# Small scale and variance instructions moved from VectorE to GpSimd, with new instruction orders, in a five-stage decoder

**Trace summary.** The page is one execution under the profiler, slowest core; times in us unless marked ns, Lnnn a source line. Parts: engine busy times, 40 slices in busy tenths (PEclk is TensorE's granted clock), DMA queues, the critical chain, the costliest instruction groups (busy, mean ns, idle before and its releaser), DMA issues.

```text
span 732.8 us, 20477 instructions
## 1 busy us (share of the span) xinstructions
PE 620.9 (85%) x7396; PEld 369.6 (50%) x7396; DVE 573.9 (78%) x1631; ACT 499.7 (68%) x1229; POOL 286.6 (39%) x472
## 2 busy tenths in 40 slices
PE   1688898675778879889999998799999999999985
PEld 0355565443455657544544444455455545545653
DVE  5589887898899996778877785777677677667895
ACT  3679899777688746367878876476667666666531
POOL 2224444576498767755655411111111111101110
PEclk9999999967799999899999999999999999999998
DMA  6875955211111001344445424334435336320111
GB/s 220 148 171 130 245 83 90 69 47 37 37 45 47 22 12 9 65 74 74 79 80 83 90 48 98 63 73 88 63 68 89 67 72 87 65 50 12 37 37 36
DMA packets 162308, 55.18 MB, mean 75 GB/s; under 512 B 148448, under 2 KB 160032, under 8 KB 161952
## 3 DMA queue, kind: packets, MB, share of 16 engines
q1 hardware_dynamic: 162208, 53.88, 36.9%
HBM read 16.89 MB, written 5.24 MB: 30 GB/s over the span
## 4 chain that ended last, share of the span: by engine, by line
PE 40%; DVE 18%; SPq 11%; DMA 10%; issue 8%; POOL 8%; ACT 5%; DVEq 0%; ACTq 0%; POOLq 0%
DMA l_kT<-l_k_stack 4%; SPq L1103 4%; DMA l1x_kT<-k_stack 3%; SPq L1100 3%; PE bank L996 3%; PE bank L1327 2%; PE bank L1275 2%; DVE mix_num_den L1539 2%; PE bank L971 2%; DMA l1a_kT<-k_stack 2%; POOL mix_hidden_parts L1488 2%; DVE l1a_neg_max L883 2%; PE bank L958 2%; PE bank L1855 2%; PE bank L1017 2%
## 5 line engine op out<-in xcount | busy, mean ns | idle before, releaser
L1230 ACT ACTIVATE l1x_probs<-bank 128x512 f32<-128x512 f32 x192 | 106.1, 595 | 51.7 <-PE bank L1304 40.5
L1175 DVE TENSOR_REDUCE l1x_neg_max<-bank 128x2 f16<-128x448 f32 (+1 forms) x192 | 116.4, 634 | 31.1 <-PE bank L1282 29.1
L883 DVE TENSOR_REDUCE l1a_neg_max<-bank 128x4 f16<-128x512 f32 x128 | 83.1, 678 | 22.3 <-PE bank L971 20.8
L931 ACT ACTIVATE l1a_probs<-bank 128x512 f32<-128x512 f32 x128 | 69.3, 593 | 19.0 <-PE bank L985 18.9
L1675 PE MATMUL bank<-mix_xT_parts,w_ternary 128*128 128x256 f16 x384 | 49.3, 278 | 12.7 <-DVE mix_hidden L1557 11.5
L564 DVE TENSOR_REDUCE l_neg_max<-bank 128x4 f16<-128x512 f32 x64 | 42.0, 668 | 11.8 <-PE bank L694 11.8
L1122 POOL TENSOR_TENSOR l1x_rstd<-l1x_var_eps,minus_half 128x1 f32<-128x1 f32 x16 | 8.8, 550 | 105.1 <-DVE l1x_var_eps L1151 105.1
L1127 POOL TENSOR_TENSOR q_stack<-l1x_q_sum,q_stack 128x512 f16<-128x512 f32 x16 | 18.5, 1159 | 77.5 <-ACT q_stack L1222 77.5
L1675 PEld LDWEIGHTS bank<-mix_xT_parts,w_ternary 128*128 128x128 f16 x384 | 36.9, 99 | 23.1 <-DVE mix_hidden L1557 14.2
L1488 POOL TENSOR_TENSOR mix_hidden_parts<-mix_hidden,mix_hidden_parts 128x256 f16<-128x256 f32 x48 | 35.3, 747 | 19.2 <-ACT mix_hidden_parts L1620 19.2
L637 ACT ACTIVATE l_probs<-bank 128x512 f32<-128x512 f32 x64 | 35.5, 617 | 3.5 <-PE bank L717 3.2
(11 more groups left out here) (265 smaller groups left out, 1805.5 us busy)
## 6 DMA issues: line engine op xcount, KB each, us to landing
ctx_projected<-mix_ctx_projected SPq DMA_DIRECT2D x16, 192.0 KB, 1.9
l1x_ctx_projected<-ctx_projected SPq DMA_DIRECT2D x16, 160.0 KB, 2.5
x_residual<-x_in SPq DMA_DIRECT2D x4, 512.0 KB, 4.6
mix_ctx_in<-ctx_in SPq DMA_DIRECT2D x16, 128.0 KB, 2.2
out_dram<-moe_out SPq DMA_DIRECT2D x16, 128.0 KB, 1.7
w_f<-w_in SPq DMA_DIRECT2D x2, 704.0 KB, 8.5
w_attn_f<-w_l_in SPq DMA_DIRECT2D x1, 1024.0 KB, 6.5
q_stack<-q_begin_in SPq DMA_DIRECT2D x1, 1024.0 KB, 5.5
```

Of the source, the lines that this page charges most:

```text
L883: dve.tensor_reduce(mm[:, 16 * j + 4 * s:16 * j + 4 * s + 4], b_s[c % 3][:].rearrange("p (r k) -> p r k", k=P), AX.X, ALU.max, negate=True ...
L931: act.activation(prob[:, c, :], b_st[c % 2][:], ACT.Exp).then_inc(s_exp, 1)
L1175: dve.tensor_reduce(mm[:, first:first + count], scores, AX.X, ALU.max, negate=True).then_inc(s_max, 1)
L1230: act.activation(prob[:, c, :], b_st[c % 2][:], ACT.Exp).then_inc(s_exp, 1)
```

**Timings so far.**

| | before |
|---|---|
| time, median of 3 | 727.1 us |
| time of the profiled execution | 734.63 us |
| its span in the profile | 732.8 us |
| TensorE matmul (PE) busy | 620.9 us (85%) |
| VectorE (DVE) busy | 573.9 us (78%) |
| ScalarE (ACT) busy | 499.7 us (68%) |
| GpSimd (POOL) busy | 286.6 us (39%) |
| mean granted TensorE clock | 0.963 |

**Task.**

```python
def layernorm(x): return (x - mean(x)) / sqrt(var(x) + 1e-5)
# stage l0: causal attention, 16 heads of 16, ternary weights, activations quantised per token to 8 bits
sx = 127 / clip(max(abs(x)), 1e-5); xq = round(x * sx) / sx      # then xq @ wq.T; again for the output
# stage mix: WKV scan over time of k = layernorm(x), v = ctx; then sigmoid(x @ w1) * (x @ w2) @ w3, ternary
# stage l1a: causal attention with rotary embedding, 32 heads of 8, 8 key heads
# stage l1x: windowed attention over x and ctx, 32 heads of 8, ALiBi bias
# stage moe: base matmul + low-rank experts, the 2 best of 6 by a softmax gate
```

**Patch.** Three instructions of l0 go from VectorE to GpSimd: the sum var + eps (in piece F1c), the three scales of the projections (F8s) and the scale of the output (T3s). In mix the sum var + eps of both norms goes too, as one instruction for a pair of blocks in place of one per block. Semaphore counts follow. The lists ORDERS, and PACE and TIMES behind them, are replaced for all five stages. The diff, cut to its core:

```diff
     ("l0", "sp"): order("""
         G-2"""),
     ("l0", "pool"): order("""
-        F8c.0-1 F8c.1-1 F1c+2"""),
+        F8c.0-1 F8c.1-1 F8s F1c+2 T3s-5"""),
     ("l0", "dve"): order("""
-        F3d F1+2 F8b.0-1 T5-6 F8b.1-1 F1b+2 S.0-2 T1-5 S.1-2 T1b-5 F8s T3-5 F1c+2 T3b-5 F3b+1 T3c-5 S.2-2 F3c+1 S.3-2
-        T3s-5"""),
+        F8b.0-1 F8b.1-1 T5-6 F1+2 S.0-2 T1-5 F1b+2 S.1-2 T1b-5 F3b+1 T3-5 F3c+1 T3b-5 F3d+1 T3c-5 S.2-2 S.3-2"""),
     ("l0", "act"): order("""
-        T4-6 F8v-1 F3f ST.0-3 ST.1-3 F5 F3+1 OE-4 ST.2-3 ST.3-3 F8a.0 T3d-5 T3e-5 F8a.1 F3e+1 M-2"""),
+        F3e M-3 T4-6 F3f F8v-1 ST.0-3 ST.1-3 F5 F3+1 OE-4 ST.2-3 ST.3-3 F8a.0 T3d-5 F8a.1 T3e-5"""),
     ("l0", "pe"): order("""
-        T4-6 M-3 ST.0-3 T5-6 S.0-2 F5 T1-5 ST.1-3 F7 S.1-2 PV-3"""),
+        PV-4 M-3 T4-6 ST.0-3 T5-6 S.0-2 F5 T1-5 ST.1-3 F7 S.1-2"""),
...
     ("mix", "pool"): order("""
-        W5.1 HB.3-4 G1-2 W7.0 HB.4-4 HB.5-4 W7.1 HB.0-3 W1+3 HB.1-3 W5.0+1 HB.2-3"""),
+        W7.0 W7.1 HB.5-4 W1+3 HB.0-3 W5.0+1 HB.1-3 HB.2-3 W5.1+1 HB.3-3 G1-1 HB.4-3"""),
     ("mix", "dve"): order("""
-        G1.1-2 G3-3 W10.0-1 HA.4-4 W1.1+3 HA.5-4 W10.1-1 W1.0+4 W11.0-1 HA.0-3 W8.0 HA.1-3 W9.0 W8.1 W4.0+1 W11.1-1
-        HA.2-3 G1.0-1 D-5 W9.1 HA.3-3 W4.1+1"""),
+        G3-3 HA.3-4 G1.1-2 HA.4-4 W10.0-1 HA.5-4 W10.1-1 W11.0-1 W1.0+4 HA.0-3 D-5 W8.0 W8.1 HA.1-3 W4.0+1 W11.1-1
+        W9.0 HA.2-3 W9.1 W4.1+1 W1.1+4 G1.0-1"""),
     ("mix", "act"): order("""
-        HA.4-4 HB.2-4 K.0 W6.0 HB.3-4 HA.5-4 W6.1 HB.4-4 K.1 HB.5-4 HA.0-3 G2.0-2 W2.1+1 G2.1-2 HA.1-3 W3.0+1 W2.0+2
-        HB.0-3 HB.1-3 HA.2-3 W3.1+1 G3-2 HA.3-3"""),
+        W6.0 HB.3-4 HA.5-4 W6.1 K.1 HB.4-4 HB.5-4 G2.0-2 HA.0-3 W3.0+1 HA.1-3 W2.0+2 G2.1-2 HB.0-3 HA.2-3 W3.1+1
+        HB.1-3 G3-2 K.0+1 HA.3-3 HB.2-3 HA.4-3 W2.1+2"""),
     ("mix", "pe"): order("""
-        HA.5-4 D-5 K.1 W3.0+1 HA.0-3 HA.1-3 W11.0-1 HA.2-3 G3-2 W11.1-1 W3.1+1 K.0+1 HA.3-3 HA.4-3"""),
+        HA.5-4 W3.0+1 K.1 D-5 HA.0-3 HA.1-3 HA.2-3 W11.0-1 W3.1+1 W11.1-1 HA.3-3 G3-2 K.0+1 HA.4-3"""),
...
     ("l1x", "sp"): order("""
-        M-2 V-2 X G"""),
+        G-1 X V-3 M-2"""),
     ("l1x", "pool"): order("""
-        F1c F8b-1"""),
...
     ("l1x", "pe"): order("""
-        ST.1-3 F5 S.4-2 T1.1-4 ST.2-3 S.5-2 F7 T4-4 ST.3-3 M-2 T5-4 S.0-1 ST.4-3 PV.0-3 ST.5-3 S.1-1 T1.0-3 S.2-1
-        ST.0-2 PV.1-3 S.3-1"""),
+        F5 S.4-2 T1.1-4 ST.2-3 S.5-2 F7 T4-4 ST.3-3 M-2 T5-4 S.0-1 ST.4-3 PV.0-3 ST.5-3 S.1-1 T1.0-3 S.2-1 ST.0-2
+        PV.1-3 S.3-1 ST.1-2"""),
...
         for at, piece, c, b, bp in pieces("l0", "pool", NB):
             yield at
             if piece == "F1c":
-                pool.wait_ge(s_f1, b * 3 + 3)
+                pool.wait_ge(s_f1, b * 2 + 2)
                 wait(pool, s_xn, b - 1)
+                pool.tensor_scalar(ve[:, bp, :], mv[:, bp, 1:2], LN_EPS, None, ALU.add).then_inc(s_nb, 1)
+                pool.wait_ge(s_nb, 3 * b + 1)
                 pool.tensor_tensor(rstd[:, bp, :], ve[:, bp, :], net.mhalf[:], ALU.pow).then_inc(s_nb, 1)
-                pool.wait_ge(s_nb, 2 * b + 1)
+                pool.wait_ge(s_nb, 3 * b + 2)
                 pool.tensor_scalar(nb[:, bp, :], mv[:, bp, 0:1], rstd[:, bp, :], -1.0, ALU.mult, ALU.mult).then_inc(s_nb, 1)
+
+            elif piece == "F8s":
+                if b == 0:
+                    pool.wait_ge(prev.s_dve, 15)
+                pool.wait_ge(s_f3, b * 3 + 2)
+                wait(pool, s_lo, 2 * (b - 1))
+                wait(pool, s_v, b - 1)
+                pool.tensor_scalar(sc[:, bp, :], net.gain_l0[:, 0:3], amax[:, bp, 1:2], None, ALU.mult).then_inc(s_sc, 1)
+            elif piece == "T3s":
+                pool.wait_ge(s_t3, b * 4 + 3)
+                wait(pool, s_x, b - 1)
+                pool.tensor_scalar(so[:, bp:bp + 1], net.gain_l0[:, 3:4], omax[:, 1:2], None, ALU.mult).then_inc(s_so, 1)
...
             elif piece == "F1b":
-                wait(dve, s_nb, 2 * (b - 1))
-                wait_apart(dve, s_f1, b * 3 + 1, net.dve_idle[:, 0:1])
+                wait(dve, s_nb, 3 * (b - 1))
+                wait_apart(dve, s_f1, b * 2 + 1, net.dve_idle[:, 0:1])
                 dve.bn_aggr(mv[:, bp, :], stats[:]).then_inc(s_f1, 1)
-            elif piece == "F1c":
-                dve.wait_ge(s_f1, b * 3 + 2)
-                dve.tensor_scalar(ve[:, bp, :], mv[:, bp, 1:2], LN_EPS, None, ALU.add).then_inc(s_f1, 1)
             elif piece == "F3b":
                 dve.wait_ge(s_xn, b + 1)
...
-            elif piece == "F8s":
-                if b == 0:
-                    dve.wait_ge(prev.s_dve, 15)
-                dve.wait_ge(s_f3, b * 3 + 2)
-                wait(dve, s_lo, 2 * (b - 1))
-                dve.tensor_scalar(sc[:, bp, :], net.gain_l0[:, 0:3], amax[:, bp, 1:2], None, ALU.mult).then_inc(s_sc, 1)
...
             elif piece == "T1b":
-                dve.wait_ge(s_t3, b * 5 + 1)
+                dve.wait_ge(s_t3, b * 4 + 1)
                 wait(dve, s_oq, 2 * b - 1)
...
                 quant_scale(0, o[:], omax[:]).then_inc(s_t3, 1)
             elif piece in ("T3b", "T3c"):
                 step = ("T3", "T3b", "T3c").index(piece)
-                dve.wait_ge(s_t3, b * 5 + step + 1)
+                dve.wait_ge(s_t3, b * 4 + step + 1)
+                if piece == "T3b":
+                    wait(dve, s_so, b)
                 quant_scale(step, o[:], omax[:]).then_inc(s_t3, 1)
-            elif piece == "T3s":
-                dve.wait_ge(s_t3, b * 5 + 4)
-                dve.tensor_scalar(so[:, bp:bp + 1], net.gain_l0[:, 3:4], omax[:, 1:2], None, ALU.mult).then_inc(s_t3, 1)
             elif piece == "T5":
-                dve.wait_ge(s_t3, b * 5 + 5)
+                dve.wait_ge(s_so, b + 1)
                 dve.wait_ge(s_y, b + 1)
                 dve.scalar_tensor_tensor(out=xb, in0=b_tail[:, 256:512], scalar=so[:, bp:bp + 1], in1=xb,
                                          op0=ALU.mult, op1=ALU.add).then_inc(s_x, 1)
...
-        def rstd_of(rstd, ve, done):
+        def rstd_of(rstd, mv, ve, done, i):
+            pool.tensor_scalar(ve[:, :, 0], mv[:, :, 1], LN_EPS, None, ALU.add).then_inc(done, 1)
+            pool.wait_ge(done, 3 * i + 1)
             pool.tensor_tensor(rstd, ve[:, :, 0], net.mhalf[:].to_broadcast([P, 2]), ALU.pow).then_inc(done, 1)
...
-        def norm_stats(sem, n, xb, stats, mv, ve, taken, pairs):
-
+        def norm_stats(sem, n, xb, stats, mv, taken, pairs):
+
+            wait(dve, sem, 2 * n)
             dve.bn_stats(stats[:], xb).then_inc(sem, 1)
-            wait(dve, taken, 2 * pairs)
-            wait_apart(dve, sem, 3 * n + 1, net.dve_idle[:, 3:4])
+            wait(dve, taken, 3 * pairs)
+            wait_apart(dve, sem, 2 * n + 1, net.dve_idle[:, 3:4])
             dve.bn_aggr(mv, stats[:]).then_inc(sem, 1)
-            dve.wait_ge(sem, 3 * n + 2)
-            dve.tensor_scalar(ve, mv[:, 1:2], LN_EPS, None, ALU.add).then_inc(sem, 1)
 
```

More of the change, by code:

```diff
@@ L112 @@
     ("l0", "pe"): order("""
-        T4-6 M-3 ST.0-3 T5-6 S.0-2 F5 T1-5 ST.1-3 F7 S.1-2 PV-3"""),
+        PV-4 M-3 T4-6 ST.0-3 T5-6 S.0-2 F5 T1-5 ST.1-3 F7 S.1-2"""),
     ("mix", "sp"): order("""
-        W3.1-1 K.1-1 K.0 W3.0+1"""),
+        K.0-2 W3.1-1 K.1-2 W3.0-1"""),
     ("mix", "pool"): order("""
-        W5.1 HB.3-4 G1-2 W7.0 HB.4-4 HB.5-4 W7.1 HB.0-3 W1+3 HB.1-3 W5.0+1 HB.2-3"""),
+        W7.0 W7.1 HB.5-4 W1+3 HB.0-3 W5.0+1 HB.1-3 HB.2-3 W5.1+1 HB.3-3 G1-1 HB.4-3"""),
     ("mix", "dve"): order("""
-        G1.1-2 G3-3 W10.0-1 HA.4-4 W1.1+3 HA.5-4 W10.1-1 W1.0+4 W11.0-1 HA.0-3 W8.0 HA.1-3 W9.0 W8.1 W4.0+1 W11.1-1
@@ L124 @@
+        HB.1-3 G3-2 K.0+1 HA.3-3 HB.2-3 HA.4-3 W2.1+2"""),
     ("mix", "pe"): order("""
-        HA.5-4 D-5 K.1 W3.0+1 HA.0-3 HA.1-3 W11.0-1 HA.2-3 G3-2 W11.1-1 W3.1+1 K.0+1 HA.3-3 HA.4-3"""),
+        HA.5-4 W3.0+1 K.1 D-5 HA.0-3 HA.1-3 HA.2-3 W11.0-1 W3.1+1 W11.1-1 HA.3-3 G3-2 K.0+1 HA.4-3"""),
     ("l1a", "sp"): order("""
-        M-2 G"""),
+        M-3 G-1"""),
     ("l1a", "pool"): order("""
-        F1c+1 V-2 F8b-1 R Rb"""),
+        R Rb V-1 F1c+2 F8b"""),
     ("l1a", "dve"): order("""
-        S.7-3 F1b+2 T1.1-6 T1b.1-6 F3+1 S.0-2 F1c+2 S.1-2 F1+3 T5-6 S.2-2 S.3-2 T1.0-5 S.4-2 T1b.0-5 S.5-2 S.6-2"""),
+        T1.1-6 T1b.1-6 F3+1 S.0-2 F1+2 S.1-2 T5-6 S.2-2 F1b+2 S.3-2 T1.0-5 S.4-2 F1c+2 T1b.0-5 S.5-2 S.6-2 S.7-2"""),
@@ L132 @@
     ("l1a", "act"): order("""
-        F8a.0-1 ST.2-4 ST.3-4 OE.1-5 T4-6 F8a.1-1 M-3 ST.4-4 ST.5-4 F8 OE.0-4 ST.6-4 ST.7-4 F5+1 ST.0-3 ST.1-3"""),
+        F8a.1-1 M-3 F8 T4-6 ST.4-4 ST.5-4 OE.0-4 ST.6-4 ST.7-4 F5+1 ST.0-3 ST.1-3 OE.1-4 ST.2-3 ST.3-3 F8a.0"""),
     ("l1a", "pe"): order("""
-        T1.1-6 F7 M-3 T4-6 ST.2-4 S.0-2 PV.0-4 T5-6 ST.3-4 S.1-2 F5+1 T1.0-5 S.2-2 ST.0-3 PV.1-4 S.3-2 ST.1-3"""),
+        T4-6 ST.2-4 S.0-2 PV.0-4 T5-6 ST.3-4 S.1-2 F5+1 T1.0-5 S.2-2 ST.0-3 PV.1-4 S.3-2 ST.1-3 T1.1-5 F7+1 M-2"""),
@@ L136 @@
     ("l1x", "sp"): order("""
-        M-2 V-2 X G"""),
+        G-1 X V-3 M-2"""),
     ("l1x", "pool"): order("""
```

(81 more changed lines are left out.)

**After the run.** The edit saved 2.8% of the run time.

The kernel after the change takes 709.01 us (median of 4 runs, 705.17 to 711.54) against 728.79 us for the kernel before on the same chip (726.78 to 732.06): a ratio of 0.972, 95% interval 0.9656 to 0.9784. It is 19.8 us faster. The forecast was 719 us, a gain of 8 us, so the gain is two and a half times the forecast one, near the lower end of the range of 707 to 729.

A forecast was written before the change was run, and what follows sets the result against it. It took TensorE as the limit in the last two attention stages, VectorE in mix, with ScalarE as near in l0. Gains of 4 us in l0 and 4 in mix, nothing later: 727.1 - 8 = 719 us, range 707 to 729.

The forecast's parts named there:

- VectorE sets the pace in mix, and 4 of the 4.9 us taken from it count: In mix, moving the variance sums (154 ns, 32 times) off VectorE, the busiest engine, gains 4 of 4.9 us.
- GpSimd has room, so nothing is counted for it: GpSimd, busy 27.06 of 58 us in l0 and 46.34 of 60 in mix, takes the moved instructions at no cost.
- In l0 the change leaves ScalarE's work alone, so 4 us, part of them from the late transposes: In l0, VectorE's relief and earlier key transposes together gain 4 us, as ScalarE is busy 53.64 of 58 us.
- the 8.2 us of the prediction: In l0 TensorE stood 8.2 us in 5 waits on the DMA transposing the keys; part of this should go.
- Nothing net for the three later stages, as TensorE is the limit in the attention stages: New orders gain nothing net in the three later stages; TensorE is busy 76.73 of 80 us in 480 to 560 us.
- The way to the other side: 0.5 us waits in 32 blocks of the TensorE-bound attention stages cost 16 us, ending at 735; slower by over 0.5%: 0.17.

The follow-up runs named there:

- the orders alone: The kernel after the change, all five stages' new lists kept, but the small instructions back on VectorE: 710.56 us, ratio 0.979 to the kernel before.
- the moves alone: The kernel before with the small instructions moved from VectorE to GpSimd, its lists of orders otherwise kept: 730.83 us against 728.2, ratio 1.0032.

**Why the direction was right and the size and its source were not.**

The main cause of the 19.8 us is the new order of the pieces, not the work moved to GpSimd. With the orders alone the kernel took 710.56 us (ratio 0.979, 0.9717 to 0.9864); with the moves alone 730.83 us (1.0032, 0.9991 to 1.0073). That the time came out faster and inside the range is in part luck: half of the 8 us forecast stood for a cause that gave nothing, and the larger parts of the gain had been counted as nothing.

- **VectorE sets the pace in mix, and 4 of the 4.9 us taken from it count.** This step failed. VectorE was the busiest there, 55.18 of 60 us, but not the limit by itself: mix's eight pairs took 100.5 us from gate to gate before, 101.4 with the moves alone and 101.1 after the change. With the moves alone VectorE was busy 2.8 us less over these pairs, and it waited 4.4 us more for GpSimd's parts of the hidden layer (11.8 us against 7.4). That fits engines that wait for each other in a ring, which work passed from one to the other does not shorten: in the kernel before, GpSimd waited 19.2 us for ScalarE's parts of the hidden layer, ScalarE 19.3 us for VectorE's hidden layer, and VectorE those 7.4 us for GpSimd. That this ring sets mix's pace was not tested. The Trainium skill, in Perfetto Trace Analysis, "Optimizing Scalar/DVE Operations", says that because GpSimd and VectorE share a read port, moving operations between them "might not help"; the run with the moves alone agrees, at a ratio of 1.0032.
- **GpSimd has room, so nothing is counted for it.** Too little in mix. From gate to gate GpSimd had 21.6 us of idle time before, 13.5 with the moves alone and 10.6 after the change; the moved sums take 453 and 261 ns there for a pair, against 154 ns for each block on VectorE, and GpSimd's work in the whole kernel rose from 286.6 to 319.2 us.
- **In l0 the change leaves ScalarE's work alone, so 4 us, part of them from the late transposes.** The size was about right, its larger source the transposes. To block 10, l0 lost 5.5 us, 127.6 to 122.1, and TensorE's idle time until the transposed keys, at its weight loads and its matmuls together, fell from 15.7 to 5.1 us (the 8.2 us of the prediction were those at the matmuls alone). With the moves alone block 10 ended at 127.0 us. The keys' lead comes from one place in VectorE's list: in the old kernel the swap that puts the second subtraction before the output update, alone, ended block 10 at 122.2 us. Its effect on the time of the old kernel was not resolved (0.9993, 0.9954 to 1.0032).
- **Nothing net for the three later stages, as TensorE is the limit in the attention stages.** This step failed too. A busy share of 76.73 of 80 us read as a limit, yet the chain of waits before the change ran 21% through DMAs and their issue, l0's among them. In l1x the key transposes landed just as the scores needed them, and TensorE waited 10.7 us for them at its weight loads and 6.3 at its matmuls (the same wait can count in both). Putting ScalarE's copies two exponentials earlier and the transposes at the head of the DMA queue removed those waits: l1x took 220.2 us instead of 225.5. Taking that lead back alone cost 4.1 us (713.11 against 709.01).
- **The seams between the stages** were not in the prediction at all, so they stood at nothing without a reason. The change also spaces the turns ahead of a stage's first more widely, so that the first pieces of mix and l1a stand among the last of the stage before. With only those spacings put back the kernel took 717.38 us: 8.4 us, the largest part that was isolated. The profiles place it where one stage meets the next: from the first gate product of mix to the last score maximum of l1a's first block 116.7 us passed before (110.5 in the profile of a kernel with the same program up to there, in which a stall of one VectorE instruction for 4.91 us did not come), 106.4 after the change and 111.9 with the old spacings put back, while l1a's pace from there on was the same, 126.0 us before and 127.0 after.
- **The way to the other side**, a wait of 0.5 us in each of 32 blocks of l1a and l1x, did not come; the waits for the transposed keys went down, and l1x's steady blocks took 13.4 us, where before they had taken 13.3 to 14.9. But an order of this kind can do it: a trial that put the load of l1x's context behind the transposes made ScalarE wait 13.0 us in 13 blocks, and the old kernel rose to 738.89 us.

What stays open: the 8.4 us of the spacings and the 4.1 us of l1x's lead are differences of medians of separate sets of runs (by the ratios to the kernel before, 0.9869 and 0.9807 against 0.972, they are somewhat larger), and they and the rest do not have to add up. With the transposes of l0 and l1x both started earlier in the old kernel it took 725.4 us against 727.16 (0.9974, 0.9947 to 1.0002), which is not resolved from nothing, though in the new kernel l1x's lead alone is worth 4.1. The rest, about 5 of the 17.6 us of the orders if they do add up, was not taken apart; taking l0's lead away from the new kernel was not tried. Whether the moves bring 1.5 us on top of the new orders (710.56 to 709.01 us) these runs do not resolve.

**What to carry to other kernels.**

A busy share near full is no proof of a limit: look in the chain of waits at what ends the remaining gaps, and a DMA that lands at the very moment of its use is one. Give such a DMA its lead by moving what releases it, and look also at what stands ahead of it in the DMA queue; then check what the move pushes back. When two engines pass work in a ring, count the time that a move adds on the one beside the time it takes from the other, and when stages overlap, look at where one ends and the next begins before the steady part.

**What the runs showed of the hardware.**

A VectorE instruction of 0.4 us can stand for 4.91 us while GpSimd does not pause. In the kernel before, VectorE's timeline has this normalisation of l1a (median of its 16: 404 ns):

```profile
296.56 4.91 DVE L877 TENSOR_SCALAR l1a_xn<-x_residual,l1a_mean_var,l1a_rstd 128x256 f32<-128x256 f32 x1
301.40 0.68 DVE L883 TENSOR_REDUCE l1a_neg_max<-bank 128x4 f16<-128x512 f32 x1
```

and GpSimd's timeline in the same time has no gap:

```profile
295.99 0.54 POOL L829 TENSOR_TENSOR l1a_rstd<-l1a_var_eps,minus_half 128x1 f32<-128x1 f32 x1
296.51 0.29 POOL L834 TENSOR_TENSOR l1a_v_ones<-l1a_projections,ones 128x64 f32<-128x64 f32 x1
296.76 1.29 POOL L1488 TENSOR_TENSOR mix_hidden_parts<-mix_hidden,mix_hidden_parts 128x256 f16<-128x256 f32 x2
298.02 1.14 POOL L849 TENSOR_TENSOR q_stack<-l1a_qk_rotated,q_stack 128x512 f16<-128x512 f32 x1
...
300.81 0.51 POOL L841 TENSOR_TENSOR l1a_rope_b<-l1a_projections,rope_sin 128x160 f32<-128x160 f32 x1
```

VectorE's instruction ended 0.15 us behind GpSimd's last, which ended at 301.32 us. Of six profiles of kernels with the old orders in mix and l1a, four show 4.91 us in this place, the one with the moves alone among them; in the two others it took 1.00 us. Of the four profiles with the new orders none has it, and their longest is 1.24 us. That the two engines' ports are the reason was not tested here. The Trainium skill's page SBUF — State Buffer, "Who interferes with whom", says that a tensor_scalar in a two-port mode and GpSimd block each other for a whole instruction, whichever comes first; this trace shows the wait going on over seven further instructions of GpSimd, and whether this instruction ran in such a mode it does not show.

The stall went on into TensorE: it idled 2.47 us for the score maximum that stood behind the stalled instruction. From 305.0 to 310.5 us its granted clock was 0.52, near the lower of its two levels, 1.2 GHz, and from 314.0 to 317.2 it was 1.00, the upper, 2.4 GHz. The 24 matmuls of mix's output took 5.24 us in the first of these stretches (first row) and 2.78 in the second (second row):

```profile
305.18 5.24 PE L1686 MATMUL bank<-w_ternary,mix_hidden_parts 128*128 128x256 f16 x24
...
314.25 2.78 PE L1686 MATMUL bank<-w_ternary,mix_hidden_parts 128*128 128x256 f16 x24
```

The mean granted clock of the whole span was 0.963 before, 0.980 with the orders alone, 0.983 after the change and 0.969 with the old spacings put back. TensorE's 7396 matmuls were busy 620.9, 606.6, 605.9 and 614.6 us in the same order, so the gain came together with a higher clock; how much of it the clock alone is worth was not separated.
